# Sequence block and dequantised projection: bias folded, residual tile transposed raw, carried state on ScalarE

## The diff under test

1. `bout` and the last norm's weight and bias are folded into `Wout` once: `fold` multiplies a 128x128 matrix with the transposed `Wout`, adds `bout` as a row, and the last features get the constant 1.0 as bias. The addition of `bout_rows` to every residual tile on GpSimd goes.
2. The weight tiles of the second product are centred (a sum, a mean and a shift, on ScalarE). The middle tile is then transposed as it is, without the normalised copy `xhat`, and the reciprocal deviation is applied when the product is added to the residual.
3. The carried state is computed on ScalarE at the end of the slot, from the last column of `z`. The column's copy `z_last` on DVE and the four operations on GpSimd go; the turned-back values are written to a buffer of their own, `z_back`.

```diff
+    FOLD_AT = -1
@@ the order of the banks, at the end of a slot
+        if n == FOLD_AT:
+            take(FF0, ("fold", 0))
+            take(FF1, ("fold", 1))
@@ SyncE
+                if n == 1 - AHEAD:
+                    for i in range(2):
+                        b, k = TURN["prep", "Win", i]
+                        sp.wait_ge(filled[b], k + 1)
+                    sp.dma_start(bout_row, bout.rearrange("(a v) -> a v", a=1)).then_inc(bout_loaded, 16)
-                if n == 2 * (LAYERS - 1):
-                    sp.wait_ge(table_step, TABLE_STEPS * (LEVELS - SHARED_LEVELS) * (LAYERS - 1))
-                    sp.dma_start(bout_rows[:, :], bout...to_broadcast([P, V])).then_inc(bout_loaded, 16)
@@ GpSimd
-                bias(middle_of(n + 1))
-                if m is not None and m + STAGES_PER_CHUNK < STAGES:
-                    carry(m)
+                if n == 0:
+                    nc.gpsimd.tensor_scalar(neg_sine[:, :], power[:, LEVELS, 1, :], -1.0, None,
+                                            ALU.mult).then_inc(neg_sine_ready, 1)
@@ ScalarE
+            def fold_out(u):
+                act.wait_ge(filled[b], k + 1)
+                nc.scalar.activation(Wout_hi[:, u * HALF:(u + 1) * HALF], bank[b][:, :],
+                                     ACT.Copy).then_inc(fold_hi_ready, 1)
+            def carry(m):
...
+                act.wait_ge(scanned, 2 * (m + 1))
+                z0, z1 = z[:, 0, CHUNK - 1:CHUNK], z[:, 1, CHUNK - 1:CHUNK]
+                nc.scalar.activation(turned[:, 0:1], z1, ACT.Copy, scale=sin).then_inc(half_turned, 1)
+                nc.scalar.activation(turned[:, 1:2], z0, ACT.Copy, scale=neg_sine[:, l:l + 1]).then_inc(half_turned, 1)
+                act.wait_ge(half_turned, 2 * (m + 1))
+                nc.scalar.activation(state[:, l, st, 0:1], z0, ACT.Identity, bias=turned[:, 0:1],
+                                     scale=cos).then_inc(state_ready, 1)
+                nc.scalar.activation(state[:, l, st, 1:2], z1, ACT.Identity, bias=turned[:, 1:2],
+                                     scale=cos).then_inc(state_ready, 1)
...
-                if mid is not None:
-                    if m is not None:
-                        act.wait_ge(mixed, m + 1)
-                    if mid > 0:
-                        act.wait_ge(filled[bw], kw + 1)
-                    norm_w(1, mid, xhat, xr[:, mid % 4, :])
...
                 if w is not None:
+                    act.wait_ge(w_ready, w + 1)
+                    nc.scalar.activation(w_nat[w % 2], w_nat[w % 2], ACT.Identity,
+                                         accum_out=w_sum[:, w:w + 1]).then_inc(w_summed, 1)
+                    act.wait_ge(w_summed, w + 1)
+                    nc.scalar.activation(w_mean[:, w:w + 1], w_sum[:, w:w + 1], ACT.Identity,
+                                         scale=-1.0 / V).then_inc(w_mean_ready, 1)
+                    act.wait_ge(w_mean_ready, w + 1)
+                    nc.scalar.activation(w_nat[w % 2], w_nat[w % 2], ACT.Identity,
+                                         bias=w_mean[:, w:w + 1]).then_inc(w_centred, 1)
                     for u in range(2):
                         b, k = TURN["weight", w, u]
...
                 for i in range(len(PREP.get(n, []))):
                     prep_out(i, n)
+                if m is not None and m + STAGES_PER_CHUNK < STAGES:
+                    carry(m)
+                if n == FOLD_AT:
+                    for u in range(2):
+                        fold_out(u)
@@ VectorE
                 if n == -1:
-                    prep_lo(-2)
+                    find_fold()
...
                     vv.tensor_scalar(minus_8_scales[:, :], par[:, PAR["scales"]:PAR["scales"] + OT], -8.0, None,
                                      ALU.mult).then_inc(tables_shared, 1)
+                    fold_lo()
...
+                if key == "back":
+                    dve.wait_ge(rstd_w_ready[1], t + 1)
+                    vv.scalar_tensor_tensor(at, bank[b][:, :], rstd_w[:, 1, t % 2:t % 2 + 1], at, ALU.mult,
+                                            ALU.add).then_inc(drained[b], 1)
...
-                        vv.tensor_copy(z_last[:, m % 2, :], z[:, :, CHUNK - 1]).then_inc(z_last_ready, 1)
-                        dve.wait_ge(z_last_ready, m + 1)
-                    back = [step(vv.tensor_tensor(z[:, part, :], z[:, part, :], turn[:, l, part, :], ALU.mult))
+                    dve.wait_ge(scanned, 2 * (m + 1))
+                    back = [step(vv.tensor_tensor(z_back[:, part, :], z[:, part, :], turn[:, l, part, :], ALU.mult))
@@ TensorE
+            def fold():
+                pe.wait_ge(fold_ready, 1)
+                pe.wait_ge(bout_loaded, 16)
+                for u in range(2):
+                    drained_of("prep", "Wout", u)
+                for u in range(2):
+                    cols = slice(u * HALF, (u + 1) * HALF)
+                    ps, full = claim("fold", u)
+                    mm(ps[:, :], fold_L[:, :], WoutT[:, cols], start=True, stop=False)
+                    mm(ps[:, :], one_row[:, :], bout_row[:, cols], start=False, stop=True).then_inc(full, 1)
...
                 if mid is not None:
-                    pe.wait_ge(xhat_ready[1], mid + 1)
                     for u in range(2):
-                        width_transpose(("middle", mid, u), xhat, u)
+                        drained_of("Wout", mid, u)
+                    for u in range(2):
+                        width_transpose(("middle", mid, u), xr[:, mid % 4, :], u)
...
                 if w is not None:
-                    pe.wait_ge(w_ready, w + 1)
+                    pe.wait_ge(w_centred, w + 1)
...
                 prep(n)
+                if n == FOLD_AT:
+                    fold()
```

More of the change, by code:

```diff
@@ L194, in sequence_block @@
         par = sb("par", [P, NPAR])
-        bout_rows = sb("bout_rows", [P, V])
+        spare = sb("spare", [P, V])
+        fold_L = sb("fold_L", [P, P])
+        fold_b = sb("fold_b", [P, 1])
+        one_row = sb("one_row", [1, P])
         WinT = sb("WinT", [P, K, P])
@@ L214, in sequence_block @@
         state = sb("state", [P, LAYERS, BATCH, 2])
-        z_last = sb("z_last", [P, 2, 2])
-        turned = sb("turned", [P, 2, 2])
+        turned = sb("turned", [P, 2])
+        neg_sine = sb("neg_sine", [P, LAYERS])
+        z_back = sb("z_back", [P, 2, CHUNK])
         small = sb("small", [P, 14, LAYERS])
@@ L255, in sequence_block @@
         Win_nat = z[:, :, :].rearrange("p a t -> p (a t)")
+        WoutT = h[:, :, :].rearrange("p a t -> p (a t)")
+        bout_row = z[0:1, :, :].rearrange("p a t -> p (a t)")
         Wout_nat = normed[:, :, :, :].rearrange("p a r d -> p (a r) d")
@@ L262, in sequence_block @@
         double_early = W2T[:, LAYERS // 2:LAYERS, :, :].rearrange("p l j d -> p (l j d)")
-        xhat = z[:, :, :].rearrange("p a t -> p (a t)")
+        w_sum = sb("w_sum", [P, OT])
+        w_mean = sb("w_mean", [P, OT])
         minus_8_scales = sb("minus_8_scales", [P, OT])
@@ L287, in sequence_block @@
         y_rotated, mixed = sem("y_rotated"), sem("mixed")
-        z_last_ready, z_last_turned, state_ready = sem("z_last_ready"), sem("z_last_turned"), sem("state_ready")
+        scanned, half_turned, state_ready = sem("scanned"), sem("half_turned"), sem("state_ready")
+        neg_sine_ready = sem("neg_sine_ready")
         yn_hi_ready, yn_lo_ready, fin_hi_ready, fin_lo_ready = (
@@ L299, in sequence_block @@
         xhat_ready = [sem(f"xhat_ready{i}") for i in range(2)]
-        xr_biased = sem("xr_biased")
+        fold_ready, fold_step, fold_hi_ready = sem("fold_ready"), sem("fold_step"), sem("fold_hi_ready")
         x_hi_ready = sem("x_hi_ready")
         w_ready, w_hi_ready = sem("w_ready"), sem("w_hi_ready")
+        w_summed, w_mean_ready, w_centred = sem("w_summed"), sem("w_mean_ready"), sem("w_centred")
         vec_step = sem("vec_step")
@@ L308, in front_buffer @@
                 return [xr[:, 0, :], xr[:, 1, :], xr[:, 2, :], xr[:, 3, :], xin[:, 0, :], xin[:, 1, :],
-                        ff[:, :, :].rearrange("p a t -> p (a t)"), bout_rows[:, :]][t]
+                        ff[:, :, :].rearrange("p a t -> p (a t)"), spare[:, :]][t]
             return xin[:, t % 2, :]
@@ L338, in lane_freed @@
             return lane
-        SPLIT = [q for n in sorted(PREP) for q in PREP[n] if q[0] in ("W1", "Wout")]
+        SPLIT = [q for n in sorted(PREP) for q in PREP[n] if q[0] == "W1"]
         block = ctx.enter_context(nc.Block())
@@ L403, in _ @@
                     sp.dma_start(rows(out, bk), xr[:, bk % 4, :]).then_inc(stored[bk % 4], 16)
-                if n == 2 * (LAYERS - 1):
-                    sp.wait_ge(table_step, TABLE_STEPS * (LEVELS - SHARED_LEVELS) * (LAYERS - 1))
-                    sp.dma_start(bout_rows[:, :], bout.rearrange("(a v) -> a v", a=1).to_broadcast([P, V])).then_inc(bout_loaded, 16)
                 load_middle(n - MID + 2)
@@ L417, in _ @@
```

(101 more changed lines are left out.)

## The program it belongs to

```python
def layernorm(x, w, b):          # D = 128 wide, with weight and bias
    mu = mean(x); var = mean((x - mu) ** 2)
    return (x - mu) * rsqrt(var + 1e-5) * w + b

def attn(x, ...):                # x: (2, 2048, 1024), D = 128, 4 layers
    h = x @ Win.T + bin
    for each layer:
        y = silu(layernorm(h, l1w, l1b))
        y = sconv(y, phz, lc)    # per feature: s[t] = p * s[t-1] + y[t], p complex, real part kept
        h = h + y * scl
        y = layernorm(h, l2w, l2b)
        h = h + silu(y @ w1.T + b1) @ w2.T + b2
    h = layernorm(h, lnl_w, lnl_b)
    return h @ Wout.T + bout     # back to 1024

def ffn(x, packed, scales, w_ortho):
    w = (nibbles(packed) - 8) * scales + w_ortho   # (1024, 1024)
    return x @ w.T

x = x + attn(norm(x), ...)       # norm: (x - mean) / sqrt(var + 1e-5), 1024 wide
x = x + ffn(norm(x), packed, scales, w_ortho)
```

## The kernel as it stood

| what | value |
|---|---|
| time, median of 3 | 920.46 us (919.26 to 920.56) |
| profiled execution, its own time | 924.39 us |
| profiled execution, span | 922.6 us |
| PE busy | 842.0 us (91%) |
| DVE busy | 605.2 us (66%) |
| ACT busy | 439.3 us (48%) |
| POOL busy | 359.9 us (39%) |
| PE busy, 140 to 180 us | 30.81 of 40 us, granted clock 0.83 |
| PE busy, 300 to 500 us | 199.55 of 200 us, granted clock 1.00 |

### Its profile

The page is one execution under the profiler, slowest core; times in us unless marked ns, Lnnn a source line. Parts: engine busy times, 40 slices in busy tenths (PEclk is TensorE's granted clock), DMA queues, the critical chain, the costliest instruction groups (busy, mean ns, idle before and its releaser), DMA issues.

```text
span 922.6 us, 11595 instructions
## 1 busy us (share of the span) xinstructions
PE 842.0 (91%) x3826; PEld 637.8 (69%) x3826; DVE 605.2 (66%) x1257; ACT 439.3 (48%) x777; POOL 359.9 (39%) x534
## 2 busy tenths in 40 slices
PE   4777777777899999999999999999999999999998
PEld 4565454555577777787777777777777777788886
DVE  6757788777867676778767675756666666334442
ACT  4655665566745454546455555545444443322111
POOL 4546667655534343434434343422222222222210
PEclk9779797888999999999999999999999999999999
DMA  7222121121102111112112111111111111121211
GB/s 275 92 69 80 57 81 58 57 90 60 45 23 73 66 69 69 68 69 70 46 69 70 69 69 46 47 46 39 50 50 47 46 46 46 47 77 61 92 69 46
DMA packets 18705, 61.07 MB, mean 66 GB/s; under 512 B 1939, under 2 KB 3030, under 8 KB 18646
## 3 DMA queue, kind: packets, MB, share of 16 engines
q1 hardware_dynamic: 18596, 60.32, 18.7%
q10 hardware_dynamic: 50, 0.01, 0.0%
HBM read 43.55 MB, written 16.78 MB: 65 GB/s over the span
## 4 chain that ended last, share of the span: by engine, by line
PE 79%; DVE 8%; ACT 8%; issue 4%; POOL 0%; DMA 0%; ACTq 0%; POOLq 0%
PE bank L1097 14%; PE bank L1099 14%; PE bank L1098 14%; PE bank L1235 9%; PE bank L1144 7%; PE bank L1091 5%; PE bank L1084 4%; PE bank L1077 4%; PE bank L1217 3%; ACT normed L577 3%; PE bank L1218 3%; PE bank L1225 2%; DVE z_last L1027 2%; DVE z L1018 1%; DVE z L1011 1%
## 5 line engine op out<-in xcount | busy, mean ns | idle before, releaser
L1097 PE MATMUL bank<-w_hi,x_hi 128*128 128x512 f32 x512 | 210.5, 411 | 1.0 <-DVE x_lo L924 1.0
L1098 PE MATMUL bank<-w_lo,x_hi 128*128 128x512 f32 x512 | 202.2, 395 | 0.0
L1099 PE MATMUL bank<-w_hi,x_lo 128*128 128x512 f32 x512 | 202.2, 395 | 0.0
L695 ACT ACTIVATE ff<-bank,par 128x512 f32<-128x512 f32 x128 | 84.4, 686 | 158.3 <-PE bank L1225 158.3
L443 POOL TENSOR_TENSOR rstd<-var,minus_half 128x4 f32<-128x4 f32 x72 | 76.9, 1068 | 204.6 <-DVE var L867 204.5
L874 DVE TENSOR_TENSOR xr<-bank,xr 128x512 f32<-128x512 f32 x128 | 86.4, 689 | 92.8 <-PE bank L1099 92.8
L426 POOL TENSOR_TENSOR rstd_w<-var_w,minus_half 128x1 f32<-128x1 f32 x64 | 48.5, 758 | 239.7 <-DVE var_w L854 238.2
L1235 PE MATMUL bank<-ff,W2T 128*128 128x512 f32 x256 | 128.8, 602 | 5.9 <-ACT ff L695 5.8
L862 DVE BATCH_NORM_STATS2 bn<-bank 128x6 f32<-128x256 f32 x144 | 54.6, 420 | 92.0 <-PE bank L1077 91.5
L1099 PEld LDWEIGHTS bank<-w_hi,x_lo 128*128 128x128 f32 x512 | 96.1, 188 | 23.7
L577 ACT ACTIVATE normed<-bank,shift,rstd 128x128 f32<-128x128 f32 x288 | 108.2, 466 | 7.1 <-POOL shift L445 7.1
(11 more groups left out here) (134 smaller groups left out, 1355.0 us busy)
## 6 DMA issues: line engine op xcount, KB each, us to landing
xr<-in_L_attn_x_dram SPq DMA_DIRECT2D x36, 512.0 KB, 4.1
out_dram<-xr SPq DMA_DIRECT2D x32, 512.0 KB, 2.9
xin<-in_L_attn_x_dram SPq DMA_DIRECT2D x26, 512.0 KB, 3.3
xr<-in_L_ffn_w_ortho_dram SPq DMA_DIRECT2D x8, 512.0 KB, 3.3
xr<-n_L_ffn_base_packed_dram SPq DMA_DIRECT2D x8, 256.0 KB, 3.6
xr<-in_L_attn_W_dram SPq DMA_DIRECT2D x1, 1024.0 KB, 5.1
z<-in_L_attn_Win_dram SPq DMA_DIRECT2D x1, 512.0 KB, 8.2
normed<-in_L_attn_Wout_dram SPq DMA_DIRECT2D x1, 512.0 KB, 6.4
```

The source lines that it names most:

```text
L695: nc.scalar.activation(ff[:, j % 2, :], bank[b][:, :], ACT.Silu, bias=col("b1", layer(c) * FT + j)).then_inc(drained[b], 1)
L1097: mm(ps, hi, w_h, start=first, stop=False)
L1098: mm(ps, hi, w_l, start=False, stop=False)
L1099: return mm(ps, lo, w_h, start=False, stop=last)
```

## Measured

Run time went up by 2.0%.

The changed kernel takes 938.61 us (935.65 to 939.53), the kernel before 919.89 us on the same chip: ratio 1.0198, interval 1.0177 to 1.0219, 18.7 us slower. The forecast was 923 us, range 915 to 931.

What follows compares the result with a forecast made beforehand. The prologue and eight weight slots, bound by a chain through DVE, TensorE and ScalarE, could move; later TensorE is nearly always busy. Sum: 920.5 + 7.5 - 1.6 - 3 - 0.5 = 922.9 us; predicted 923, range 915 to 931.

Steps and rivals of the forecast that it cites:

- -2.2 us on DVE: Weight slots: dropping the kept column's copy, 2.15 us long, was to save DVE 2.2 us a slot.
- the added ScalarE work: Weight slots: two weight-tile passes near 1.24 us each, a small one and 0.8 us of carry, much of it filling idle time.
- net of -0.2 us a slot: Eight weight slots: the copy's saving against ScalarE's new operations was to leave -0.2 us a slot, -1.6 in all.
- prologue step: Prologue: slot 0's first front transposes wait until DVE drains the fold from bank FF0, delaying a tight chain by about +7.5 us.
- Slot 9: Slot 9 was to lose the column copy, the normalising pass of 1.23 us and its waits: -3 us.
- steady part: From about 250 us on, TensorE is busy nearly throughout with unchanged work; small gaps were to give -0.5 us.
- the forecast's own fast case: ScalarE's passes fit its idle time, eight slots win 1.5 us each, prologue stall partly absorbed: about 913 us; faster given 0.3.

## Review

### Why the forecast missed

The kernel became 18.7 us slower (938.61 beside 919.89 us, ratio 1.0198), where 923 us and 2.4 us of loss were forecast. The main cause is where the carried state was put: four small operations at the end of ScalarE's slot, behind its last wait and ahead of the next slot's first normalisation. With the carry put back on DVE and GpSimd alone, 11.7 us came back (ratio 1.0071); with the four operations left on ScalarE but moved into its idle time ahead of the weights' copies, 9.9 us came back (1.0090).

The failed step is "-2.2 us on DVE" for the removed column copy. It rested on a true reading: the copy took 2.15 us because it ended with GpSimd's addition of a weight tile. But then the 2 us are no property of the copy. The next DVE instruction starts at the same moment, inside the same addition, and it waits as the copy did: without the copy the first product with the table took up to 2.68 us, with it 0.69, and the whole stretch shrank by 0.2 us a slot. That the addition is the cause of the copy's length was shown on the kernel before: with the addition cut to one column no copy took over 0.171 us, and the kernel was 20.0 us faster. That such a product waits is what the Trainium skill states in SBUF — State Buffer, section "Who interferes with whom": a DVE instruction with two SBUF inputs contends with a GpSimd instruction that reads SBUF, and issue order decides who blocks. The trace agrees, with 2.68 us for a product of two SBUF tiles that started inside a 2.95 us addition. The copy reads one SBUF tile, and for it the measured times stand by themselves: 2.15 us inside the addition, 0.17 us with the addition cut.

With the 2.2 us struck out, the added ScalarE work stood with nothing against it. The carry had been put at 0.8 us, an estimate; it measured 1.1 us, or 0.97 us between the last weight copy and the normalisation beside none without it. The forecast said that much of the added ScalarE work would fill its waits. That holds for the centring, which stands ahead of the wait for the transposes, and not for the carry, which stands behind it; the two were lumped in one sentence. The net of -0.2 us a slot came out at +1.0: from one start of ScalarE's first MLP operation to the next, the eight weight slots took 165.5 us before and 173.5 us after, some 4 of these 8 us being the centring in slot 1.

The centring was judged from one slot in mid-stretch, where it does hide: without it slots 2 to 9 each stayed within 0.5 us of the kernel after. In slot 1 ScalarE first serves a second front tile, and TensorE waited 5.6 us for the first centred tile. Leaving the centring out gave 3.6 us back (1.0159), and slot 1 fell from 27.8 to 23.7 us. The forecast never looked at that slot.

The prologue step was right in mechanism and nearly in size: +7.5 us forecast, about 7.3 us in the trace, where the front transposes waited until DVE had drained the fold's bank. It said that the fold's matmuls hide in this stall; they do, but they are 4.1 us of it. So only 3.2 us were left to win by giving the fold other banks, and that returned 4.0 us, with some 3 us of uncertainty (1.0154).

Slot 9 was put at -3 us and fell by 0.9 (20.3 to 19.4). The steady part was put at -0.5 us and rose by 1.1 us (526.0 to 527.1 for the 22 slots behind slot 9). With the carry put back alone it took 524.1 us, 1.9 below before: a gain was there, larger than forecast, and the carry cost 3.0 us, most of it in the two slots of the second chunk with a final norm, where it again stands ahead of the normalisation (27.8 and 24.5 us, beside 26.7 and 23.4 with the carry on GpSimd and 27.1 and 23.8 before). With fold wait, centring and carry all taken back, the kernel was level with before (1.0008, interval 0.9988 to 1.0029). So the GpSimd bias and the 32 normalising passes that the change removed bought about what the fold costs: in the traces 1.9 us in the steady part and 0.9 us in slot 9, beside 4.1 us of fold matmuls.

The range of 915 to 931 us rested on the net of the weight slots, and its upper end left no room for the removed copy to win nothing. Its lower end left out the forecast's own fast case: 920.5 + 7.5 - 12 - 3 - 0.5 is 912.5 us with none of the prologue's stall absorbed, and less with some of it.

What stays open: the traces spread the cost unevenly over the slots, and the level of the granted clock differs between them, so single gains can be off by more than their operations explain. That the place of the carry is the largest part does not hang on this, since both ways of taking it back gave far more than the uncertainty of some 3 us: 11.7 and 9.9 us.

### What to carry to other kernels

When an instruction is long because it waits for another engine, ask what starts next in its place: removing the waiter moves the wait, and only the cause (here the 2.95 us addition) is worth removing. Work moved to an engine with idle time costs nothing only if it stands ahead of the wait that makes the idle time; behind it, the 1.1 us went into the slot's period almost whole on average (8.0 us over eight slots came back when it was moved). Judge a periodic stretch also by its first slot, whose extra work can undo what holds in the middle, and ask of a one-off preparation both who drains its bank and who uses the bank next.

### What the runs showed of the hardware

- A DVE instruction that started inside a GpSimd addition of two SBUF tiles waited for the addition's end, whatever its own size: a copy of two columns, 0.17 us alone, took 2.15 us, and a product of 0.69 us took up to 2.68 us.
- It goes the other way round too. GpSimd's addition cut to one column started inside DVE's scan and took 0.77 to 0.83 us in all eight slots, ending with the scan (161.04 and 161.05 us in one slot); an addition of one column elsewhere on GpSimd took 0.19 us.
- Four dependent operations on one column cost ScalarE 1.1 us, though each handles one element per partition; the sum over 1024 columns took 1.04 us and 0.19 us for reading the accumulator.
- The granted clock was 0.85 in the weight slots before and 0.93 with the addition cut, and the kernel gained 20.0 us where eight stalls of 2 us make 16. Whether the clock gave the rest was not tested apart.
